# Item 0's linear attention, norm, queries and keys ahead of item 1's sampling, and the last tile's tap product behind item 0's

### What does this kernel compute?

```python
x = x + dcnv3(group_norm(x))        # deformable 3x3 sampling, 16 groups, softmax mask, out_w
x = linear_attention(x)             # Q, K = softplus(...); KV = K V; wv = Q KV / (Q sum K)
t = tokens(x)                       # [item, 256 tokens, 128]
h = tanh(q[:, :, None] + k[:, None])            # q, k of layernorm(t), 16 wide
e = exp(einsum('bijq,qo->bij', h, Wa) + ba)     # 256 x 256 scores of each item
t = t + (e / e.sum(-1)) @ layernorm(t)
t = t + product_key_ffn(layernorm(t))
t = t + nonlocal_attention(layernorm(t))
t = t + moe(layernorm(t))
```

### What does the change do?

VectorE's tap product of tile 3 moves from ahead of item 0's five products to behind them. On VectorE, item 0's linear attention moves ahead of item 1's first product, and the norm goes between its two halves. GpSimd takes the norm's power ahead of item 1's sums. ScalarE copies tile 3's window weights behind item 0's keys, values and tokens, out of bank 7 instead of bank 5. TensorE takes the tokens between the two parts of tile 3's weight sums, and similarity weights, transposes, queries and keys ahead of item 1's images; the first scores come one accumulation earlier.

```diff
-        WINW_BANKS = (4, 5, 4, 5)
+        WINW_BANKS = (4, 5, 4, 7)
@@ GpSimd
-            for b in range(0, 6):
+            for b in range(0, WIN):
                 window_adds(b)
             ln_pow(HALVES[0])
-            for b in range(6, NBAT):
+            for b in range(WIN, NBAT):
                 window_adds(b)
@@ VectorE
-            def weighted_images(b):
+            def weighted_images(b, between=None):
...
                 for a in (1, 0):
+                    if between and a == 0:
+                        between()
...
-            tap_product(3)
             weighted_images(0)
             weighted_images(1)
...
             weighted_images(4)
+            tap_product(3)
...
             residual(0)
-            weighted_images(5)
             ticket = linear_attended(0)
+            weighted_images(5, lambda: norm_apply(ticket, t_b[:], HALVES[0]))
             weighted_images(6)
-            norm_apply(ticket, t_b[:], HALVES[0])
             weighted_images(7)
@@ ScalarE
             query_logs(0)
-            window_copy(3)
             act.wait_ge(s["zeros_ready"], 3)
             key_values(0)
             tokens_copied(0)
+            window_copy(3)
@@ TensorE
             window_sums(3, range(0, 4))
             key_sums(0)
+            tokens(0)
             window_sums(3, range(4, K2))
-            pe.wait_ge(s["winw_ready"], TILES)
-            tokens(0)
             numerators(0)
-            images_again(7)
-            accumulate(5)
             pe.wait_ge(s["peer_in"], 16)
             pe.wait_ge(s["keys_ready"], 2)
-            pe.wait_ge(s["kvs_ready"], 1)
             similarity_weights(0)
+            pe.wait_ge(s["x2T_ready"], 1)
+            transposed(1, 0, bank(T1_BANK[0]))
+            queries_and_keys(0)
+            images_again(7)
+            pe.wait_ge(s["winw_ready"], TILES)
+            accumulate(5)
             images_again(8)
-            transposed(1, 0, bank(T1_BANK[0]))
             accumulate(6)
-            queries_and_keys(0)
             images_again(9)
             accumulate(7)
+            scores(0)
             accumulate(8)
-            scores(0)
             accumulate(9)
```

### What does the profiler show before the change?

The page is one execution under the profiler, slowest core; times in us unless marked ns, Lnnn a source line. Parts: engine busy times, 40 slices in busy tenths (PEclk is TensorE's granted clock), DMA queues, the critical chain, the costliest instruction groups (busy, mean ns, idle before and its releaser), DMA issues.

```text
span 202.9 us, 2907 instructions
## 1 busy us (share of the span) xinstructions
PE 157.6 (78%) x880; PEld 95.2 (47%) x880; DVE 144.8 (71%) x715; ACT 81.8 (40%) x178; POOL 59.6 (29%) x104
## 2 busy tenths in 40 slices
PE   7889788998879889792975199001689999999993
PEld 2268578896767646431322036000633676433330
DVE  1662898990199983599997949999876465855551
ACT  4473657001633979439973138102001422532110
POOL 8691100472045830112351253534512002000000
PEclk9987999999999999996799669855585999999998
DMA  6930000000000000000000000000000000000001
GB/s 196 392 164 0 3 0 2 0 3 0 0 2 3 3 0 3 0 2 0 3 2 0 0 0 2 0 2 0 0 3 0 0 2 0 0 5 0 0 0 52
DMA packets 1283, 4.27 MB, mean 21 GB/s; under 512 B 113, under 2 KB 881, under 8 KB 1010
## 3 DMA queue, kind: packets, MB, share of 16 engines
q1 hardware_dynamic: 1120, 3.90, 5.1%
q10 hardware_dynamic: 146, 0.17, 0.3%
HBM read 3.81 MB, written 0.26 MB: 20 GB/s over the span
## 4 chain that ended last, share of the span: by engine, by line
PE 42%; DVE 34%; ACT 11%; issue 5%; POOL 5%; DMA 2%; POOLq 0%; ACTq 0%; DVEq 0%
PE ps L1206 37%; ACT arena L1081 6%; DVE wprod L657 4%; DVE simr L783 3%; DVE arena L716 3%; DVE candr L800 2%; DVE arena L641 2%; PE ps L1305 2%; POOL gn_sh L337 2%; DVE conv_sb L787 2%; DVE xl L481 2%; DMA x_sb<-x 2%; DVE conv_sb L778 2%; PE ps L1216 1%; DVE bst L470 1%
## 5 line engine op out<-in xcount | busy, mean ns | idle before, releaser
L1206 PE MATMUL ps<-idle_work 128*128 128x512 bf16 (+2 forms) x76 | 25.3, 467 | 5.4 <-DVE veps L475 3.2
L1206 PE MATMUL ps<-arena,w_first 128*32 128x256 f32 (+1 forms) x200 | 19.5, 371 | 6.8 <-ACT arena L1081 5.9
L366 POOL TENSOR_TENSOR wprod<-wprod 128x256 f32<-128x256 f32 x20 | 14.2, 729 | 29.9 <-DVE wprod L657 29.9
L1081 ACT ACTIVATE arena<-qrep,kcol 128x256 f32<-128x256 f32 x50 | 20.3, 493 | 0.2
L657 DVE TENSOR_TENSOR wprod<-ps,win_w 128x640 f32<-128x640 f32 x20 | 15.5, 816 | 5.7 <-ACT win_w L1012 5.7
L360 POOL TENSOR_TENSOR rstd<-veps,neg_half 128x2 f32<-128x2 f32 x10 | 7.1, 709 | 42.1 <-DVE veps L475 42.1
L1206 PEld LDWEIGHTS ps<-arena,w_first 128*32 128x32 f32 (+1 forms) x200 | 13.1, 141 | 11.9 <-ACT arena L1081 7.5
L1206 PE MATMUL ps<-xlT,w_moe 128*128 128x512 f32 x36 | 18.7, 620 | 0.0
L1206 PEld LDWEIGHTS ps<-idle_work 128*128 128x128 bf16 x76 | 8.1, 117 | 17.7 <-issue 9.0
L1206 PE MATMUL ps<-w_first,wprod 128*128 128x128 f32 x100 | 13.0, 277 | 0.4 <-POOL wprod L366 0.4
L395 POOL TENSOR_TENSOR arena<-conv_sb 128x64 f32<-128x64 f32 (+5 forms) x28 | 7.2, 295 | 19.1 <-DVE conv_sb L787 19.1
(11 more groups left out here) (251 smaller groups left out, 336.5 us busy)
## 6 DMA issues: line engine op xcount, KB each, us to landing
w_moe<-pack_moe SPq DMA_DIRECT2D x1, 1728.0 KB, 10.3
w_peer<-pack_peer SPq DMA_DIRECT2D x1, 1057.5 KB, 6.7
w_conv<-pack_conv SPq DMA_DIRECT2D x1, 280.0 KB, 3.9
x_sb<-x SPq DMA_DIRECT2D x1, 256.0 KB, 3.6
out<-out_sb SPq DMA_DIRECT2D x1, 256.0 KB, 2.2
w_mid<-pack_mid SPq DMA_DIRECT2D x1, 232.0 KB, 3.9
w_first<-pack_first ACTq DMA_DIRECT2D x1, 167.0 KB, 3.4
rows<-row ACTq DMA_DIRECT2D x1, 2.8 KB
```

The lines of the kernel that those rows point to most:

```text
L366: nc.gpsimd.tensor_tensor(w[:, 0:2], w[:, 0:2], w[:, 2:4], ALU.add).then_inc(s["wsum_ready"], 1)
L1081: last = nc.scalar.activation(htan[:, b % 2, j, :], qrep[:, batchcols(n)], ACT.Tanh, bias=kcol[:, g:g + 1])
L1206: return nc.tensor.matmul(out, lhsT, rhs, start=start, stop=stop)
```

### How fast was the old version?

| what | us |
|---|---|
| three runs | 208.87, 209.12, 205.28 (median 208.87) |
| profiled execution, its own time | 204.66 |
| its span | 202.9 |
| TensorE, VectorE, ScalarE, GpSimd busy | 157.6, 144.8, 81.8, 59.6 |
| item 0's accumulated sampling leaves TensorE (copy starts) | 47.74 |
| numerators of item 0 on TensorE | 55.56 to 56.72 |
| linear attention of item 0 up to the norm's statistics, VectorE | 56.84 to 59.20 |
| item 1's five products start on VectorE | 55.17, 59.11, 62.16, 64.43, 66.12 |
| first tanh of item 0's scores | 64.89 |
| norm of two tiles where GpSimd does nothing (start, us) | 82.97, 0.60 |

### What was predicted before the run?

The prediction took VectorE as the bound where the change acts and TensorE as the bound of the front. Its terms summed to 0.8 to 0.9 us later (0.4%); it predicted 209.2 us, between 204.9 and 211.2.

### Did it help?

Change in run time: +1.4%.

The changed kernel took 209.3 us as the median of its runs (208.15 to 212.02), the kernel before 208.2 us (205.28 to 209.12). The ratio is 1.0144, with a 95% interval from 1.0087 to 1.0201: slower, by about 3.0 us (0.0144 of 206 us), and the interval reaches just past 2%. The forecast was 209.2 us, and 0.4% slower. The kernel before has runs of 205 to 207 us and runs near 209 us, the latter with a granted clock of 0.860 to 0.868 and without a trace; the ratios leave these out, so they give 3.0 us where the two medians give 1.1 us (0.5%).

What follows compares the result with a forecast made beforehand.

Steps and rivals of the forecast that it cites:

- Front: Start of item 0's sampling: moving one tap product away gains about 0.25 us, as TensorE is saturated; the product then hides.
- Restart of VectorE 0.6 us later: Middle, behind item 0's sampling: VectorE restarts 0.6 us later than 55.17 us, with the linear attention first.
- Norm at 0.6 us instead of 1.46: Middle: the norm of two tiles should cost 0.6 us with GpSimd idle, instead of 1.46 us, giving 0.85 us back.
- Wait of some 0.8 us for the ring slot: Item 1's third product: VectorE waits some 0.8 us while TensorE does queries and keys, images and sums first.
- Earlier tanh brings nothing: Item 0's scores: tanh starts 3 us earlier, but its last two groups wait for VectorE's sums, so nothing is collected.

### Why the forecast had the direction and missed the size

The forecast was a slowdown of 0.8 to 0.9 us (0.4%), to 209.2 us. Measured were 209.3 us against 208.2, and a ratio of 1.0144 (1.0087 to 1.0201), about 3 us. The nearness of the two times is luck: the forecast's own sum, laid on its median of 208.87 us, gives 209.7 to 209.8 and not 209.2, and the ratio of 1.0144 is taken against times near 206 us, from which the same sum gives 206.8 to 206.9.

**Main cause.** The new order leaves TensorE idle for 2.34 us ahead of item 0's transposes, its granted clock falls from 1.00 to 0.50, and the work right behind it is what VectorE waits for: its third product of item 1 goes into a buffer of the ring that TensorE's sums have to free first. Transposes, queries and keys, images and sums take 0.66, 1.60, 1.54 and 2.04 us at the lower clock, and 0.58, 1.06, 0.87 and 1.28 us where nine idle matmuls fill the gap and the clock stays at 1.00. VectorE's wait for its third product of item 1 is 3.10 us in the one case and 1.02 in the other, and the stretch from the copy of item 0's sampling to its last tanh is 30.03 us in the one and 27.95 in the other: 2.08 us for the clock. All three traces of kernels with the new order and no idle matmuls there show the fall, each behind a gap of 2.34 us, and none of the three with them does. How much a fall costs varies: with the tap product back ahead the clock was down only to about 64 us instead of 66, and the stretch took 29.34 us. In the whole time the clock shows where the tap product is back ahead in both kernels: a ratio of 1.0179 (1.0121 to 1.0237) without idle matmuls, and 1.0024 (0.9983 to 1.0065) with them in this gap and in a later one.

**Front, wrong in sign.** The forecast was that without the tap product ahead of them item 0's five products start sooner, which gains about 0.25 us. VectorE did start them sooner behind TensorE's weight sums, and TensorE's images came 0.43 us sooner (2.56 us behind its weight sums instead of 2.99). But the forecast took the moved tap product to hide for free, a cost put at nothing. It runs beside GpSimd's last two sums of item 0, which go from 1.41 to 2.68 us, while the product itself goes from 1.51 to 2.06; the copy of item 0's sampling came 0.64 us later, counted from the same mark. With that move alone on the kernel before, the ratio was 1.0051 (1.001 to 1.0093). Where TensorE comes late to the weight sums (at 36.5 to 36.7 us instead of 35.45), as it did in the changed kernel's own traces, the move costs 1.1 to 1.2 us: 12.93 us from that mark to the copy, against 11.75 and 11.84 with the product ahead. The Trainium skill, page "SBUF — State Buffer", section "Who interferes with whom", says that a VectorE instruction with two SBUF inputs contends with a GpSimd instruction that reads SBUF, over a shared port pair that is "an exclusive lock". The trace agrees: GpSimd's first sum starts at 45.99 us, the product at 46.03 us and ends 2.06 us later, at 48.09; the second sum ends at 48.67, 0.58 us behind it. The products of images with weights, which have one input in PSUM, ran beside the same sums at their usual 1.55 us.

**Restart of VectorE 0.6 us later: right, counted from the copy.** Behind item 0's sampling VectorE starts again with item 0's linear attention. From the copy to this restart it took 8.15 us instead of 7.43 to the first product in the kernel before, 0.72 us more.

**Norm at 0.6 us instead of 1.46: right.** Moved away from GpSimd's sums, the norm of item 0's two tiles took 0.60 us.

**Wait of some 0.8 us for the ring slot: the mechanism was right, the size was not.** The forecast was that VectorE's third product of item 1 waits because TensorE has queries and keys, images and sums ahead of the buffer it needs. The wait was there and TensorE's list caused it, but it measured 3.10 us. The forecast has no term for what the new idle stretch does to TensorE's clock. At full clock the wait measured 1.02 us, and the order as a whole cost 0.79 us from the copy to the last tanh (27.95 us against 27.16). The forecast's 0.8 to 0.9 us is for the whole and has the gain of 0.25 us in it, so for this stretch alone it stands at 1.05 to 1.15 us: the order was forecast near its size, and a little too dear.

**Earlier tanh brings nothing: right.** The forecast was that the tanh of item 0's scores starts 3 us earlier, but that its last two groups wait for VectorE all the same. Counted from the copy the first tanh came 2.53 us earlier (14.62 us behind it instead of 17.15), and the last two groups waited 3.06 and 2.10 us for VectorE's sums.

The sum of the profiled pair is 0.64 (collision, net) + 0.79 (order) + 2.08 (clock) = 3.51 us of 4.8; the other 1.3 us lie in code that was not changed. Of these, 1.09 us lie where the clock was lower ahead of the change (0.77 instead of 1.00 from 27 to 32 us), and no run shows that the change has to do with it. With the collision undone and both gaps of TensorE filled, the kernel took 206.82 us against 209.98 us for the changed one on the same chip, a ratio to the kernel before of 1.0024 (0.9983 to 1.0065).

What stays open: why the clock in some traces falls behind the later wait of 1.12 us and in others does not, though that wait is the same. The kernel before, the one with the tap product moved alone and the changed one keep 1.00 there; in the three other traces of kernels without the five added idle matmuls there it falls.

### What carries over to other kernels?

When a step is moved, look at each engine's new idle time as well as at its new waits: an idle stretch of TensorE that costs nothing by itself can put the next steps at half the clock, and these may be the ones that everything waits for. A step that "hides" beside another engine hides only if the two do not slow each other; read which engine is busy in the place it moves to, and whether such pairs already show longer rows in the trace (the norm took 1.46 us beside GpSimd's sums and 0.60 without them). And an edit that keeps the clock up in one place has to be judged by the whole time, since the fall can come in the next gap.

### What did the runs show of the hardware that was not expected?

- Around a gap of 2.34 us in TensorE's work the clock fell from 1.00 to 0.50, in three traces of three. In the changed kernel it fell at 60 us, inside the gap (58.67 to 61.01 us), and was still 0.50 up to 66 us, though TensorE worked from 61 us on; with the tap product back ahead it fell near 61 us, when TensorE had been at work again since 59.94 us, and was down only to about 64 us.
- In both kernels with only this gap filled the clock fell at 86 us, where a wait of 1.12 us and smaller ones came before: similarity products of 6.48 and 5.38 us instead of 3.70. The kernel with the tap product back ahead and nothing filled fell there too (5.40 us, at 88 us), so no run shows that the filling moved the fall. With five more idle matmuls there the products were back at 3.70 us.
- One tap product of VectorE beside two GpSimd sums: 2.06 us instead of 1.51, and 2.68 instead of 1.41. Apart they take 2.92 us in all, together 2.68 us from the first start to the last end: only 0.24 us is saved by running them side by side.
